# Separate waits for separate PSUM banks in the last block of a graph-attention layer, and a last addition and store by tile

### What is the reference?

```python
# x: (8192, 512) f32, adj: (8192, 8192) int32, W: (512, 64), fc: 64 -> 512, fc1: 512 -> 1024, fc2: 1024 -> 512
h = layernorm(x)
Wh = h @ W
e = leaky_relu((Wh @ a_src)[:, None] + (Wh @ a_dst)[None, :], 0.2)
h_prime = softmax(where(adj > 0, e, -9e15), axis=1) @ Wh
x = x + h_prime @ fc_w.T + fc_b                       # fc, "x1" in the kernel
h2 = layernorm(x)
m = gelu(h2 @ fc1_w.T + fc1_b)                        # fc1
return x + m @ fc2_w.T + fc2_b                        # fc2, the last addition
```

### Which lines change?

In the last block, fc and turn_h2 are called with own_bank. The first half's then wait for no reader, only for their own inputs (hT_ready, xhat2_ready); the second half's wait for the readers of the first half, which had the same banks. Behind the last fc2, the addition of fc2's result goes by tile of 128 rows: the matmuls of the first tile signal by themselves (fc2_first), each tile has its own addition, and each its own store of 256 KB in place of one of 512 KB.

```diff
@@ SyncE, after the last iteration
                 if p:
                     sp.wait_ge(out_added, 2 * NB - 1)
                     store(NB - 1, 0)
-                sp.wait_ge(out_added, 2 * NB - 2 + 2 * p)
-                store(NB - 2 + p, 1)
+                else:
+                    sp.wait_ge(out_added, 2 * NB - 2)
+                    store(NB - 2, 1)
+            for t in range(2):
+                sp.wait_ge(last_added, t + 1)
+                row = (NB - 1) * 512 + 256 + P * t
+                sp.dma_start(out[row:row + P, :], xrows[:, 2 + t, :]).then_inc(stored[1], 16)
             for p in range(2):
-                sp.wait_ge(stored[p], 16 * NB)
+                sp.wait_ge(stored[p], 16 * (NB + p))
@@ TensorE
-            def fc(m, p, t, to=turn[:, 1, :]):
+            def fc(m, p, t, to=turn[:, 1, :], own_bank=False):
 
                 if p == 0 and t == 0:
                     pe.wait_ge(hT_ready, m + 1)
-                if p == 1 and t == 0:
-                    pe.wait_ge(h2l_ready, 4 * m + 2)
-                if t:
-                    pe.wait_ge(x1_done, 4 * m + (2 * p + 1))
+                if own_bank:
+                    if p:
+                        pe.wait_ge(x1_done, 4 * m + 2)
+                else:
+                    if p == 1 and t == 0:
+                        pe.wait_ge(h2l_ready, 4 * m + 2)
+                    if t:
+                        pe.wait_ge(x1_done, 4 * m + (2 * p + 1))
...
-            def turn_h2(m, p, t, to=turn[:, 1, :]):
+            def turn_h2(m, p, t, to=turn[:, 1, :], own_bank=False):
                 pe.wait_ge(xhat2_ready, 4 * m + (2 * p + t + 1))
-                if t == 0:
+                if own_bank:
+                    if p:
+                        pe.wait_ge(h2l_ready, 4 * m + 2)
+                elif t == 0:
                     pe.wait_ge(x1_done, 4 * m + (2 * p + 2))
                 else:
                     pe.wait_ge(h2l_ready, 4 * m + (2 * p + 1))
@@ fc2, after the third matmul of a tile
+                    if m == NB - 1 and p == 1 and h == HC - 1 and t == 0:
+                        mm.then_inc(fc2_first, 1)
@@ the last block's first and second loop, TensorE
-                    fc(m, 0, j - 4, to=acc[:, j % 2, :])
+                    fc(m, 0, j - 4, to=acc[:, j % 2, :], own_bank=True)
...
-                    turn_h2(m, 0, j - 6, to=acc[:, 2 + j % 2, :])
+                    turn_h2(m, 0, j - 6, to=acc[:, 2 + j % 2, :], own_bank=True)
...
-                    fc(m, 1, j - 3, to=acc[:, j % 2, :])
+                    fc(m, 1, j - 3, to=acc[:, j % 2, :], own_bank=True)
...
-                    turn_h2(m, 1, j - 5, to=acc[:, 2 + j % 2, :])
+                    turn_h2(m, 1, j - 5, to=acc[:, 2 + j % 2, :], own_bank=True)
@@ VectorE, at the end
-            add_out(m, 1)
+            dve.wait_ge(out_biased, 2 * NB)
+            for t in range(2):
+                dve.wait_ge(fc2_done if t else fc2_first, 2 * NB if t else 1)
+                xr = xrows[:, 2 + t, :]
+                dve.tensor_tensor(xr, rowp[:, t, :], xr, ALU.add).then_inc(last_added, 1)
```

More of the change, by code:

```diff
@@ L307, in gat_layer @@
         fc2_done = sem("fc2_done")
+        fc2_first = sem("fc2_first")
+        last_added = sem("last_added")
         out_added = sem("out_added")
```

### What does the profiler show before the change?

One profiled execution on the slowest core, in us unless ns is written; L12 is line 12 of the kernel. 1 busy time (PEld: TensorE's weight loads), 2 busy tenths in 40 slices (PEclk: granted clock), 3 DMA queues, 4 the chain that ended last, 5 costly groups with the idle time before them and its releaser, 6 DMA issues.

```text
span 1672.4 us, 34521 instructions
## 1 busy us (share of the span) xinstructions
PE 1627.4 (97%) x14155; PEld 1501.3 (90%) x14155; DVE 1251.8 (75%) x2371; ACT 1200.9 (72%) x1534; POOL 73.8 (4%) x173
## 2 busy tenths in 40 slices
PE   9977899999999999999999999999999999999988
PEld 9967789999999999999999999999999999999977
DVE  6778788786787778786777778786777778786642
ACT  3879988777777777777777777777777777777322
POOL 2210000000000000000000000000000000000000
PEclk9998899999999999999999999999999999999999
DMA  9999998888888888989888889889889889887010
GB/s 233 242 248 266 230 256 209 196 199 215 206 209 204 204 203 211 199 197 213 207 206 206 202 200 213 200 197 212 207 206 205 205 197 215 201 196 188 27 38 26
DMA packets 173358, 330.23 MB, mean 197 GB/s; under 512 B 19088, under 2 KB 19344, under 8 KB 171152
## 3 DMA queue, kind: packets, MB, share of 16 engines
q1 hardware_dynamic: 104720, 202.14, 49.8%
q10 hardware_dynamic: 68352, 125.86, 33.8%
q0 software_dynamic: 128, 0.03, 0.0%
HBM read 311.14 MB, written 16.81 MB: 196 GB/s over the span
## 4 chain that ended last, share of the span: by engine, by line
PE 89%; DMA 3%; DVE 3%; ACT 2%; SPq 1%; issue 1%; ACTq 0%; POOL 0%; DVEq 0%; POOLq 0%
PE acc L805 19%; PE acc L807 19%; PE turn L849 7%; PE turn L851 7%; PE turn L850 7%; PE rowp L860 7%; PE rowp L861 7%; PE rowp L862 7%; DMA adj_ring<-in_adj 3%; PE rowp L744 2%; PE turn L838 2%; PE turn L726 1%; PE turn L828 1%; PE turn L829 1%; ACT byte_ring L606 1%
## 5 line engine op out<-in xcount | busy, mean ns | idle before, releaser
L805 PE MATMUL acc<-uv,edges 128*128 128x195 bf16 x4096 | 741.4, 251 | 20.9 <-DVE edges L1100 13.7
L807 PE MATMUL acc<-uv,signs 128*128 128x195 bf16 x4032 | 726.8, 250 | 0.0
L805 PEld LDWEIGHTS acc<-uv,edges 128*128 128x128 fp8e4 x4096 | 407.0, 99 | 82.6 <-issue 64.0
L606 ACT ACTIVATE byte_ring<-adj_ring 128x2048 int8<-128x2048 int32 x238 | 451.0, 1895 | 29.6 <-DVE edges L1071 21.6
L615 ACT ACTIVATE signs<-srows,sd_tab 128x512 int8<-128x512 f32 x552 | 434.7, 866 | 20.6 <-PE acc L807 20.6
L807 PEld LDWEIGHTS acc<-uv,signs 128*128 128x128 fp8e4 x4032 | 399.2, 99 | 1.0
L646 ACT ACTIVATE m_f<-turn,c 128x256 f32<-128x256 f32 x256 | 121.1, 473 | 361.3 <-PE turn L851 361.3
L849 PE MATMUL turn<-h,w1h 128*128 128x256 f32 x1024 | 302.7, 296 | 1.9 <-DVE h L1199 1.9
L851 PE MATMUL turn<-h,w1l 128*128 128x256 f32 x1024 | 289.2, 282 | 0.0
L850 PE MATMUL turn<-h,w1h 128*128 128x256 f32 x1024 | 288.7, 282 | 0.0
L1204 DVE TENSOR_TENSOR m_l<-m_f,m_h 128x256 fp32r<-128x256 f32 x256 | 107.6, 420 | 172.1 <-ACT m_h L647 172.1
(11 more groups left out here) (138 smaller groups left out, 1546.3 us busy)
## 6 DMA issues: line engine op xcount, KB each, us to landing
adj_ring<-in_adj SPq DMA_DIRECT2D x480, 256.0 KB, 4.2
adj_ring<-in_adj ACTq DMA_DIRECT2D x472, 256.0 KB, 5.3
xnext<-in_x SPq DMA_DIRECT2D x32, 512.0 KB, 7.1
out_rows<-xrows SPq DMA_DIRECT2D x32, 512.0 KB, 5.6
adj_ring<-in_x SPq DMA_DIRECT2D x28, 256.0 KB, 10.3
uv<-in_adj SPq DMA_DIRECT2D x24, 256.0 KB, 12.7
adj_more<-in_adj SPq DMA_DIRECT2D x24, 256.0 KB, 14.8
adj_last<-in_adj SPq DMA_DIRECT2D x24, 256.0 KB, 14.6
```

Of the source, the lines that this page charges most:

```text
L606: act.activation(byte_ring[:, i % BYTES, :].bitcast(I8), adj_at(16 * n + i), ACT.Sign, scale=-1.0, bias=0.5)\
L805: pe.matmul(acc[:, s, 0:PART], eb[:, (b // 4) % 2, b % 4, P * s:P * s + P, k], uv[:, c, 0:PART], start=(c == 0), stop=(c == NT - 1), skip_ ...
L807: mm = pe.matmul(acc[:, s, PART:2 * PART], sign_bytes(16 * n + b, FP8)[:, P * s:P * s + P, k], uv[:, c, PART:2 * PART], start=False, stop= ...
```

### How fast was the old version?

| | |
|---|---|
| median of 3 runs | 1682.09 us (1677.98 to 1683.96) |
| profiled execution, its own time | 1674.35 us |
| its span | 1672.4 us |
| granted TensorE clock, mean | 0.991 |
| busy: TensorE / VectorE / ScalarE / GpSimd | 97% / 75% / 72% / 4% |
| chain that ended last, by engine | TensorE 89%, DMA 3%, VectorE 3%, ScalarE 2% |
| TensorE idle ahead of the second fc and the two turns, last block, first half | 0.60, 0.70, 0.70 us |
| the same, second half | 0.60, 0.70, 0.70 us |
| TensorE idle ahead of the last block's first fc1 | 0.60 us |

### Did it help?

The edit hardly moved the run time (-0.44%).

| | before | after |
|---|---|---|
| median, run in turns on the same chip (12 runs each) | 1679.4 us (1673.61 to 1683.96) | 1671.82 us (1666.7 to 1675.99) |
| ratio | | 0.9956, 95% interval 0.994 to 0.9973 |
| span of the profiled execution | 1672.4 us | 1667.0 us |
| granted TensorE clock, mean | 0.991 | 0.993 |
| stretch from the last 1.54 us wait to the end of the span | 80.78 us | 74.34 us |

The kernel is faster by 0.44% (0.27% to 0.60%), 7.6 us between the medians.

What follows compares the result with a forecast made beforehand. TensorE was taken to bound the kernel (97% busy). Freed waits of 5.2 us, less 0.5 coming back at the turns, plus 1.1 at the end, sum to 5.8 us (0.34%): 1676.3 us, between 1673 and 1680.

Steps and rivals of the forecast that it cites:

- The size of the six stops: Last block, three per half, at the second fc and both turns: waits for readers of other banks, together 5.2 us.
- What comes back at the turns: Last block's turns still need their normalised rows: up to 0.2 us returns at a turn, 0.5 us over both halves.
- The end: After the last matmuls: splitting the addition frees some 0.6 us, the half-size last store another 0.5 us.
- The wait that stays: Before the last block's first fc1: TensorE still idles 0.60 us, waiting for the low half of h2 itself.
- The stated way to be slower: Earlier normalisation pushes the low half of m back on VectorE, fc2 waits too, the stops double: 1687.3 us.
- The time itself: Whole kernel: 1676.3 us, between 1673 and 1680, from a gain of 5.8 us or 0.34%.

### Why the mechanism was right and the time was missed

**Main cause of the outcome.** TensorE no longer stops six times in the last block's two halves, where an fc or a turn of h2 waited for the reader of another bank. With only these waits freed the kernel took 5.23 us less from its first addition of fc2's result (at some 275 us) to its end; with only the last addition and store by tile 1.34 us less; with both 6.46. Between the fc2 behind the last attention and the start of the last matmul, freeing only the two fc waits took away 1.63 us, only the four turn waits 3.57, and all six 5.17. These are readings of one trace each. The timed runs alone would not show it: with the freed waits alone the median fell by 2.6 us (interval 0.5 to 5.4), with the end alone by 0.8, which its interval can't tell from nothing.

**The size of the six stops: right.** The forecast took each as the surplus of the distance between two matmul starts over the usual 0.23 us, plus 0.11 us by which the first fc matmul after a stop holds its follower longer, and summed 5.2 us. The idle times that the trace names (0.60, 0.70 and 0.70 us in each half) would have given only 4.0. The 5.23 us above, which are net of what comes back at the turns, confirm the distances. The forecast left out one small thing: a turn that had to stop also held its follower, 0.38 to 0.39 us where an unhindered one takes 0.35, some 0.13 us over four turns.

**What comes back at the turns: too high.** The forecast let up to 0.2 us return at a turn, 0.5 us in all, because the normalised rows came only 0.15 us ahead of TensorE. In the trace after, the first turn's rows were ready 0.13 us ahead of TensorE and the second's 0.02 us. The second turns of the two halves started 0.27 and 0.25 us after the matmul before, instead of 0.23, and held their followers for 0.41 us instead of 0.35: some 0.2 us returned in both halves, and nothing at the first turns. For the first turn the forecast's own subtraction gave this: its rows are done 13.97 us behind the fc2 after the last attention before, and 13.98 after. For the second turn VectorE ran earlier: once TensorE no longer held back the second fc, its addition and its normalised rows came 0.80 us sooner (18.14 us behind that fc2 before, 17.34 after).

**The end: nearly right.** The addition's part was forecast at 0.6 us and is 0.59. The store's part was put at 0.5 us and is 0.68: from the last addition's end to the span's end 2.63 us, where it was 3.31. This was 1.27 us against a forecast of 1.1. The two parts were read in the traces and not run apart.

**The wait that stays: right.** The first fc1 of the block was forecast to go on waiting for the low half of h2, 0.60 us; it waits 0.61.

**The stated way to be slower: did not occur.** Normalisation did not hold the low half of m back so far that fc2 waited: the only fc2 wait left in the last stretch is the one of 1.54 us behind the attention, which was there before.

**The time itself: the step that failed.** What failed is the base from which the gain was subtracted, and the range put around it. 1676.3 us was forecast with a lower bound of 1673, and 1671.82 us measured. The forecast subtracted 5.8 us from 1682.09, the median of three runs, and allowed only 3.3 us below. Of the 4.5 us missed,
- 2.7 us are that base: over 12 runs the kernel before has a median of 1679.4 us (and of 1677.87 over 23 later ones);
- some 0.65 us are the terms above (6.46 us measured from the first addition on, against 5.8): some 0.3 us less came back at the turns, the end gave 0.17 more, and the stops some 0.13 more;
- the other 1.1 us (7.58 us between the medians, less 6.46) is put down to the draw of the first 275 us, which is argued, not separated: the interval of the ratio, 0.994 to 0.9973, spans 4.5 to 10.1 us and holds 6.46.

The trace ahead of the forecast had a warning: its execution took 1674.35 us, below all three timed runs of the same kernel (1677.98 to 1683.96). A range around their median should have reached down to that execution less the gain, 1668.55 us.

**Where the spread comes from.** In six profiled executions, of the kernel before, the changed one and four with parts of the change, the first addition came between 275.04 and 282.97 us, a spread of 8 us in work that is the same in all six. From there to the fc2 behind the last attention all took between 1316.56 and 1316.75 us. Up to the first addition the mean busy share of the DMA engines is 0.99 to 1.01 in all six, and they move much the same amount, some 66.5 MB, which makes 242 GB/s in the shortest of these stretches and 235 in the longest; from the first addition to 400 us their share is 0.87 to 0.89. So the transfers leave no slack in the first stretch, and its length is their rate. That they set it is a reading of the traces, which no run here tests, and why the rate differs stays open. The first stretch is also where the granted TensorE clock is low, mostly between 60 and 240 us. Windows of the kernel before, and below them of the kernel with the freed waits alone (stretch, its length, busy time of TensorE, its weight loads, VectorE, ScalarE and GpSimd, clock, DMA share, GB/s):

```profile
0.00:275.04 275.04, 240.88 (x2136) 226.03 (x2137) 216.60 (x455) 217.32 (x267) 27.86 (x53) 0.94 1.00 242
180.00:240.00 60.00, 51.18 (x456) 47.82 (x455) 47.76 (x91) 53.32 (x61) 1.53 (x4) 0.88 1.00 253
240.00:400.00 160.00, 160.00 (x1408) 147.42 (x1408) 128.62 (x240) 122.85 (x158) 5.16 (x14) 1.00 0.89 207
```

```profile
0.00:282.97 282.97, 243.65 (x2136) 227.41 (x2137) 216.99 (x455) 217.09 (x267) 27.86 (x53) 0.93 1.00 235
180.00:240.00 60.00, 45.38 (x399) 42.44 (x398) 42.87 (x81) 49.96 (x56) 1.53 (x4) 0.86 0.98 238
240.00:400.00 160.00, 158.62 (x1397) 146.22 (x1396) 127.88 (x237) 122.63 (x155) 4.43 (x12) 1.00 0.88 206
```

From 180 to 240 us TensorE is busy for 51.18 and 45.38 of 60 us, and the granted clock averages 0.88 and 0.86 of full speed, between its two levels of 1.2 and 2.4 GHz; from 240 us on it is busy almost throughout and the clock is 1.00. Over whole runs clock and time go together, if loosely: among the 12 of the changed kernel those with a mean clock of 0.993 have spans of 1665.0 and 1667.0 us, those with 0.986 and 0.987 spans of 1672.3 and 1674.2, and those with 0.990 spans from 1666.8 to 1671.6. Whether the clock lengthens the first stretch or only follows from TensorE's waiting in it is not shown. The Trainium skill ("TensorE: Matmul & The Clock Gate", Part 1) says that the throttled state is the default and that activity releases it; the low clock beside idle time here, and the full clock where TensorE is busy, agree.

### What carries over to other kernels?

Where results go to separate banks, let each wait only for its own inputs and for the last reader of its own bank; a wait inherited from a shared bank costs its full surplus where no other work fills it, here some 0.87 us each (5.23 us for six), and freeing several adds up if the real inputs are ready just in time. Price such a stop by the distance between the starts of the two instructions around it, not by the idle time alone (0.60 to 0.70 us against 0.87). A gain smaller than the spread of whole runs is read between landmarks in the traces that both kernels have, and a forecast of an absolute time needs a range that holds the base's own spread.

### Not expected of the hardware

The part of the kernel from 275 us to the end of attention repeats to 0.02 us in five of six executions, each some 1316.57 us long, and to 0.19 us in the sixth, although DMA moves 203 GB/s on the mean from 400 to 1560 us; the spread of 8 us comes whole from the 275 us before, where the mean busy share of the DMA engines is 0.99 to 1.01.
